# 120 waits at the head of ScalarE's program in a four-layer kernel (two selective scans, a sign feed-forward, a mixture of experts)

**Profile.** The page is one execution under the profiler, slowest core; times in us unless marked ns, Lnnn a source line. Parts: engine busy times, 40 slices in busy tenths (PEclk is TensorE's granted clock), DMA queues, the critical chain, the costliest instruction groups (busy, mean ns, idle before and its releaser), DMA issues.

```text
span 725.8 us, 13125 instructions
## 1 busy us (share of the span) xinstructions
PE 647.4 (89%) x4408; PEld 552.4 (76%) x4409; DVE 543.4 (75%) x1030; ACT 527.9 (73%) x1295; POOL 444.4 (61%) x396
## 2 busy tenths in 40 slices
PE   4768999999994669499999999989969999999995
PEld 2348999999993423399999999987747677777684
DVE  6897999999997895779999999987712544443316
ACT  2959999999996969599999999965523322222374
POOL 0036999999997340379999999970763133343400
PEclk9957999999997869689999999999989999999998
DMA  6032554445550000125545454470222233333173
GB/s 182 12 66 79 146 144 136 142 139 146 137 138 1 0 2 13 54 96 147 151 138 148 140 146 142 127 224 30 94 88 79 73 95 108 102 105 105 58 240 116
DMA packets 57578, 77.85 MB, mean 107 GB/s; under 512 B 8112, under 2 KB 38480, under 8 KB 57520
## 3 DMA queue, kind: packets, MB, share of 16 engines
q1 hardware_dynamic: 53728, 66.75, 31.7%
q0 software_dynamic: 3792, 10.36, 4.0%
HBM read 58.21 MB, written 18.87 MB: 106 GB/s over the span
## 4 chain that ended last, share of the span: by engine, by line
PE 77%; DVE 10%; ACT 9%; issue 1%; another core or an unknown queue 1%; POOL 1%; DMA 1%; ACTq 0%; DVEq 0%
PE bank L1152 24%; PE bank L1175 15%; PE bank L1220 12%; PE bank L1154 4%; ACT tok_a L770 3%; PE bank L1228 3%; PE bank L1229 3%; PE bank L1171 2%; PE bank L1065 2%; DVE st L371 2%; PE bank L1318 1%; DVE arena L469 1%; PE bank L1077 1%; PE bank L1292 1%
## 5 line engine op out<-in xcount | busy, mean ns | idle before, releaser
L975 POOL TENSOR_TENSOR arena<-arena,rings 128x512 f32<-128x512 f32 x256 | 317.6, 1292 | 22.8 <-DVE arena L572 21.8
L572 DVE TENSOR_TENSOR_SCAN arena<-rings,bank 128x512 f32<-128x512 f32 x256 | 301.9, 1211 | 14.3 <-PE bank L1154 12.2
L1152 PE MATMUL bank<-rings,tok_a 128*128 128x128 f32 x1536 | 217.9, 279 | 4.7 <-ACT rings L867 4.7
L1152 PEld LDWEIGHTS bank<-rings,tok_a 128*128 128x128 f32 x1536 | 196.4, 196 | 5.5 <-issue 5.5
L877 ACT ACTIVATE rings<-arena,a_sb 128x512 f32<-128x512 f32 x256 | 180.4, 792 | 0.8 <-DVE arena L572 0.8
L1175 PE MATMUL bank<-ident,arena 128*128 128x128 f32 x1024 | 152.5, 273 | 1.1 <-POOL arena L975 1.1
L867 ACT ACTIVATE rings<-ident,b_tok 128x128 f32<-128x128 f32 x384 | 135.1, 470 | 0.4 <-ACT tok_a L832 0.4
L1175 PEld LDWEIGHTS bank<-ident,arena 128*128 128x128 f32 x1024 | 119.4, 141 | 2.0 <-POOL arena L975 2.0
L1015 POOL DMA_INDIRECT y_tok<-rings,dest x47 | 45.8, 974 | 89.2 <-DVE rings L712 88.9
L948 ACT ACTIVATE silu<-bank 128x176 f32<-128x176 f32 x47 | 14.9, 318 | 84.0 <-PE bank L1220 84.0
L867 ACT ACTIVATE rings<-tok_a,b_tok 128x256 f32<-128x256 f32 x128 | 74.0, 578 | 0.0
(11 more groups left out here) (174 smaller groups left out, 944.3 us busy)
## 6 DMA issues: line engine op xcount, KB each, us to landing
rings<-c_rows SPq DMA_DIRECT2D x128, 256.0 KB, 3.4
w_sb<-w SPq DMA_DIRECT2D x18, 352.0 KB, 4.2
x_sorted<-zeros SPq DMA_DIRECT2D x47, 128.0 KB, 3.3
rings<-x_sorted SPq DMA_DIRECT2D x47, 128.0 KB
arena<-w SPq DMA_DIRECT2D x2, 2048.0 KB, 13.0
residual<-x SPq DMA_DIRECT2D x4, 512.0 KB, 5.7
tok_a<-y_tok SPq DMA_DIRECT2D x4, 512.0 KB, 7.5
w_sb<-y_tok SPq DMA_DIRECT2D x4, 512.0 KB, 8.3
```

The source lines that it names most:

```text
L572: dve.tensor_tensor_scan(state[:, u % STATE_RING, :], abar[:, u % ABAR_RING, :], bank[u % B_RING][:, :], 0.0, ALU.mult, ALU.add).then_inc( ...
L975: pool.tensor_tensor(s, s, crep[:, k % CREP_RING, :], ALU.mult).then_inc(hc_ready, 1)
L1152: pe.matmul(o, tok_a[:, c, h * P:(h + 1) * P], v_ring[:, s % V_RING, j, 0:P], start=True, stop=True)
```

**Starting point.**

| What | us |
|---|---|
| Median of three runs (726.75 to 728.38) | 728.0 |
| The profiled execution's own time | 727.62 |
| Its span | 725.8 |
| TensorE matmuls busy | 647.4 (89%) |
| VectorE busy | 543.4 (75%) |
| ScalarE busy, 1,295 instructions | 527.9 (73%) |
| GpSimd busy | 444.4 (61%) |
| ScalarE's first table load (L760) starts, lasts | 0.74, 1.28 |

**Reference program.**

```python
# x: 4 x 512 tokens of 256 features
x = x + _layernorm(_L0_attn_ref(_layernorm(x), ...))   # selective scan, 16 states
x = x + _layernorm(_L0_ffn_ref(_layernorm(x), ...))    # sign(x) @ sign(w).T
x = x + _layernorm(_L1_attn_ref(_layernorm(x), ...))   # second selective scan
x = x + _layernorm(_L1_ffn_ref(_layernorm(x), ...))    # 16 experts, top 2, and 2 shared ones

def _L1_ffn_ref(x, gate_w, w1, w2, w3, sw1, sw2, sw3):
    ...
    scores = jax.nn.softmax(t @ gate_w.T, axis=-1)
    weights, indices = jax.lax.top_k(scores, TOP_K)
    for e in range(N_EXPERTS):
        w_e = jnp.sum(jnp.where(indices == e, weights, 0.0), axis=-1)
        y = y + _swiglu(t, w1[e], w3[e], w2[e]) * w_e[:, None]
    z = _swiglu(t, sw1, sw3, sw2)
    return (y + z).reshape(shape)
```

**Patch.** ScalarE's program gets 120 waits on the semaphore of the first input load in front of everything else; they compile to 60 instructions. They ask for nothing that later work does not need as well: once the load has landed, each is met.

```diff
@@ -36,6 +36,7 @@
 SHARED_FIRST = 14
 ZERO_TILES = 2
+PROGRAM_SHIFT = 120
 SHARED_CHUNKS, ROW_STORES = 4, 11
@@ -890,6 +891,8 @@
                     if s + AHEAD < STEPS:
                         input_part(s + AHEAD)
 
+            for _ in range(PROGRAM_SHIFT):
+                act.wait_ge(ld_x[0], 16)
             for name, q in in_turn(into_ssm, range(Q)):
                 stage(name, q, 0)
             scan(0)
```

**Forecast.** It took the serial prologue and TensorE's steps in the shared chunks to lie on the path that sets the end: 728.0 - 7.8 + 1.5 = 721.7 us, between 718.5 and 729.

**After the run.** Run time stayed within half a per cent, up by 0.45%.

| | before | after |
|---|---|---|
| Median, us (10 runs each) | 728.08 (726.04 to 728.78) | 730.65 (729.86 to 732.85) |
| Ratio, 95% interval | | 1.0045 [1.0032, 1.0057] |
| The profiled execution's own time, and its span | 727.62, 725.8 | 732.28, 730.5 |
| First square root of ScalarE starts | 6.44 | 10.44 |
| First matmul of the first scan starts | 56.5 | 61.1 |

The kernel became 0.45% slower, 3.3 us by the interval's middle (2.3 to 4.1). The two profiled executions differ by 4.7 us in both time and span; they are single draws from runs that spread over about 3 us.

What follows compares the result with a forecast made beforehand.

Steps and rivals of the forecast that it cites:

- the head: Start of ScalarE's program: 60 added instructions partly hidden by 1.9 us of waiting, costing +1 to +2 us, carried to the end.
- the table load: Start of ScalarE's program, at 0.74 us before: if it comes behind the 60 instructions, about 1.3 us more is exposed.
- the reading of the hole: Shared chunks: ScalarE's 5.07 us stand is its instruction load held behind GpSimd's scatters; moving it earlier gives -7.8 us.
- The way to the other side: Held-up load only moves elsewhere under scatters or into the tile loop, stall stays, about 730 us; chance of slower 0.22.

**Why the prediction was wrong.**

**The measured outcome is the head, and it was mis-sized.** The forecast put the price of the 60 instructions at +1 to +2 us, on the ground that ScalarE had 1.9 us to spare between the landing of the first rows and its first square root. The slack was right (1.88 us). What was missing was a duration for an instruction that holds two waits already met: with the table load counted, +1.5 us leaves room for about 2.1 us, 35 ns each. It measured 76 ns, so the 60 took 4.58 us, and the table load of 1.28 us came behind them as the forecast feared. Together 4.58 + 1.28 - 1.88 = 3.98 us; the square root started 4.00 us later, the first scan 4.6 us, and the kernel took 3.3 us more (2.3 to 4.1). That this is the cause, and not the shift, was shown by two runs. With the same 60 instructions waiting for something that is there from the start, the square root came 1.34 us late and the kernel cost +1.2 us (0.2 to 2.1). With 120 instructions it came 8.95 us late and the kernel cost +9.2 us (7.4 to 11.0). The delays of the head, 1.34, 4.00 and 8.95 us, and the losses, 1.2, 3.3 and 9.2 us, go together. The agreement is not exact in every part: in the one profiled execution of the first of these two kernels only 0.3 us of the 1.34 are left when the second scan ends, and in it and in the one with 120 instructions 1.6 us came instead from a slower restart of TensorE in the shared chunks, at a granted clock of 0.50 where it was 0.66 on average before. So the +1.2 us of the first kernel are not shown to be the head's.

**That the head's delay is carried to the end was right.** The forecast said so because the prologue is a serial chain. The square root came 4.00 us late, the first scan started 4.6 us late and the second ended 4.5 us late.

**The step that gave the wrong sign was the reading of the hole.** In the shared chunks ScalarE stands for 5 us for something that no engine releases, and TensorE loses 7.8 us. The forecast read this as a load of ScalarE's program held up behind GpSimd's scatters, which 60 instructions would move out of their way, and took 7.8 us off for it: most of the 9 us between its 721.7 us and the 730.65 measured. The first half of that happened: the load moved from 532 to 504 us, ahead of the first scatter at 511. The hole did not change: two steps took 15.88 us instead of 15.84, between the same chunks, and it stood between the same chunks again with 120 instructions. A load that is gone from the stretch can't be what the engine waits for there. The Trainium skill, "Runtime: NRT & Kernel Launch", section "Instruction fetch mechanics", says that the sequencer streams its program by itself and that the cost of crossing a block is "mostly hidden"; this trace agrees, since a load moved by some 30 us and no wait moved with it.

**What the hole follows is the scatters, as far as these runs go.** With them begun 14 us later it lasted about 26 us instead of 9, to the end of their even row. With them held to the progress of the chunks it came a chunk earlier, ended when they paused, and came a second time in VectorE, in an operation that has nothing to do with ScalarE and started 2.8 us after the matmuls it needs had ended. In these two, and before and after the change, the long wait ended within about 2 us of the last scatter of an even row, one scatter every 1.27 us without a break (before: 540.5 and 541.45; after: 544.8 and 546.64); shorter late waits ended while the row still ran. The pause follows from the hole: the scatters are held to the chunks' progress, which the hole stops, so they run dry, and then the wait ends.

What is late in the hole is a result of TensorE. Before the change ScalarE copied one 7.9 us after its matmul had ended, and 22.3 us after it with the scatters begun later; outside the hole it took 0.03 us. What starts the hole is less clear. It began once some 4 to 10 us of scatters had gone out one every 1.27 us, but this was read from the traces after the fact, and where ScalarE was struck, VectorE's work on the slots of the routed tokens had also ended within about 1 us of the start of that row; a kernel in which the scatters never run evenly was not tried. By which path they hold up a wait stays open too: no run separated a late signal from an instruction that could not be issued.

**The way to the other side was named with the right time and half the reason.** The forecast's strongest rival, given a chance of 0.22, said that the hole stays and the head's price gives about 730 us; 730.65 were measured. The hole was to stay because the load moves to another bad place; it stayed because the load had no part in it. That chance was too small against a reading that rested on one coincidence in time.

**What to carry to other kernels.**

Instructions that only wait are not free once their wait is met: they run one after another, here at 76 ns each, and whatever the compiler places behind them, such as a table load, loses its cover. So padding at the head of a program belongs where the engine waits anyway, on something that is met early: that cut its price here from 3.3 to 1.2 us. Whether loading the table ahead of it would save the rest was not tried. A hole without a releaser beside a transfer is not yet a held-up program load: look first in the instruction queues whether a load lies in it, and what ends it.

**What the runs showed of the hardware.**

- An instruction with two met waits took ScalarE 76 ns (60 of them, 4.58 us; 120 of them, 9.54 us with one pause of 0.33 us).
- The table load in front of the first activation ran at 0.74 us in the kernel before, ahead of the wait for that activation; with 60 instructions in front, released early, it ran at 6.48, behind the wait. It took 1.28 us each time. The Trainium skill, "ScalarE activation tables: per-element evaluation and per-set limits", section "What a function is on this engine", gives 1,283 ns for it, and the trace agrees.
- Indirect scatters of 128 rows (128 KB at a time, 0.96 us of GpSimd each) went out every 1.27 us while ScalarE waited up to 11.35 us, and VectorE once 4.93 us (2.18 before), for results of TensorE; the long waits ended about when the scatters paused. In the longest, the matmul had ended 22.3 us before its result was copied. The path is open.
- After the hole, in which TensorE stood for about 6 us, a group of eight matmuls that takes 2.53 us at a granted clock of 1.00 took 4.02 us at 0.66 on average or, in two other runs, 5.06 us at 0.50, which is the lower of the two levels (1.2 GHz).
